# Attention values and their low parts in one stationary tile, with the missing column's product on GpSimd

## What was changed

The stationary tile of the values `va` holds 64 high columns, a column of ones, and the low parts of columns 1 to 63. One pass with `ph` and one with `pl` then stand for the three passes; the low parts' output rows 65 to 127 are brought down by a DMA and added by GpSimd. Column 0's low part has no room: for nine of sixteen chunks a third matmul with a mostly zero tile `vx` makes it, and for seven GpSimd multiplies `ph` by the column and adds up, and one matmul (`fold`) puts the sum into `ps_v`. ScalarE writes the full exponential back into `ps_s` after the rounded one, and VectorE makes the whole of `pl` from PSUM; the next scores wait for that. `qp` is gone: the first pass loads its weights from the queries with a stride of four elements. GpSimd takes over the subtractions for the low parts of queries and keys (`take_low`). The maxima are stored positive, and the rows of `k2` are -1.

```diff
...
+        SUMS = PER - 1
+        NX = 2 * PER - SUMS
+        TAIL = 3
...
-            qp = sb("qp", [P, L], F32R)
...
-            vh = sb("vh", [P, 2, KC, P], F32R)
-            vl = sb("vl", [P, 2, KC, P], F32R)
+            va = sb("va", [P, 2, KC, P], F32R)
+            vx = sb("vx", [P, 2, NX, P], F32R)
+            vl0 = sb("vl0", [P, 2, KC])
+            acc = sb("acc", [P, QB])
+            part = sb("part", [P, 2, QB])
+            accr = sb("accr", [P, 2, QB], F32R)
...
+            def own_product(c):
+                if c == KC - 2:
+                    return NX - 1
+                return c // 2 if c % 2 == 1 else None
+            def sums_before(n):
+                return n // PER * SUMS + sum(own_product(c) is None for c in range(2 * (n % PER)))
...
+                def low_rows(block_):
+                    sp.wait_ge(s["o_ready"], block_ + 3)
+                    if block_ > 1:
+                        sp.wait_ge(s["o_added"], block_ - 1)
+                    sp.dma_start(o_lo[1:DH, block_ % 2], o_all[DH + 1:P, block_ % 2]).then_inc(s[f"o{block_ % 2}_low"], 16)
...
-                    pool.tensor_copy(vh[:, hh, at, 0:DH], vf[:, hh, at]).then_inc(s["vh_ready"], 1)
...
-                    pool.tensor_tensor(vl[:, hh, at, 0:DH], vf[:, hh, at], vh[:, hh, at, 0:DH].bitcast(F32), ALU.subtract)\
+                    pool.tensor_tensor(va[:, hh, at, DH + 1:], vf[:, hh, at, 1:], va[:, hh, at, 1:DH].bitcast(F32), ALU.subtract)\
                         .then_inc(s["v_split"], 1)
...
-                def low_part(g, n):
-                    pool.wait_ge(s["p_ready"], g * SLOTS + (n + 3))
-                    stand_alone(pool, s["turns"])
-                    at = slice(QB, 2 * QB)
-                    pool.tensor_tensor(pl[:, n % NP, at], pf[:, n % NP, at], ph[:, n % NP, at].bitcast(F32),
-                                       ALU.subtract).then_inc(s["pl2_ready"], 1)
+                def first_column(g, hh):
+                    if g > 1:
+                        pool.wait_ge(s["sums"], TAIL + (g - 1) * NQB * SUMS)
+                    pool.wait_ge(s["vh_ready"], g * NQB + NQB)
+                    pool.tensor_tensor(vl0[:, hh].unsqueeze(2), vf[:, hh, :, 0:1], va[:, hh, :, 0:1].bitcast(F32), ALU.subtract)\
+                        .then_inc(s["vl0_ready"], 1)
+                def own_products(g, hh):
+                    pool.wait_ge(s["vl0_ready"], g + 1)
+                    pool.tensor_copy(vx[:, hh, 0:NX - 1, 0:1], vl0[:, hh, 1::2].unsqueeze(2)).then_inc(s["vx_ready"], 1)
+                    pool.tensor_copy(vx[:, hh, NX - 1:, 0:1], vl0[:, hh, KC - 2:KC - 1].unsqueeze(2)).then_inc(s["vx_ready"], 1)
+                def take_low(base, hh, i):
+                    pool.wait_ge(s["cut_ready"], base * NQB + (i + 1))
+                    pool.wait_ge(s[f"low{i % 2}"], base * 64 + 32 * (i // 2))
+                    pool.tensor_tensor(low[:, i % 2], raw[hh][:, i * QB:(i + 1) * QB].bitcast(F32),
+                                       cut[:, i % 2].bitcast(F32), ALU.subtract).then_inc(s["low_ready"], 1)
+                def first_sums(g, hh, n):
+                    qb, c2 = n // PER, n % PER
+                    if n == 0:
+                        pool.wait_ge(s["vl0_ready"], g + 1)
+                    pool.wait_ge(s["p_ready"], g * SLOTS + (n + 1))
+                    for j in range(2):
+                        c = 2 * c2 + j
+                        if own_product(c) is not None:
+                            continue
+                        p = ph[:, n % NP, j * QB:(j + 1) * QB].bitcast(F32)
+                        low0 = vl0[:, hh, c:c + 1].broadcast_to([P, QB])
+                        done = g * NQB * SUMS + sums_before(n) + j
+                        scaled = (g * NQB + qb) * (SUMS - 1) + c // 2
+                        if done > 0:
+                            pool.wait_ge(s["sums"], TAIL + done)
+                        if c == 0:
+                            pool.tensor_tensor(acc[:], p, low0, ALU.mult).then_inc(s["sums"], 1)
+                            continue
+                        add = part[:, scaled % 2]
+                        pool.tensor_tensor(add, p, low0, ALU.mult).then_inc(s["scaled"], 1)
+                        pool.wait_ge(s["scaled"], scaled)
+                        if c < KC - 4:
+                            to = acc[:]
+                        else:
+                            if g * NQB + qb > 1:
+                                pool.wait_ge(s["fold_done"], g * NQB + qb - 1)
+                            to = accr[:, qb % 2]
+                        pool.tensor_tensor(to, acc[:], add, ALU.add).then_inc(s["sums"], 1)
+                def whole(g, qb):
+                    pool.wait_ge(s[f"o{qb % 2}_low"], 16 * ((g * NQB + qb) // 2 + 1))
+                    pool.tensor_tensor(o_st[:, qb % 2], o_lo[:, qb % 2], o_all[0:DH, qb % 2], ALU.add).then_inc(s["o_added"], 1)
...
                 def head(pr, hh, prepare):
                     g, nxt = pr * 2 + hh, pr * 2 + (hh + 1)
                     for n in range(SLOTS):
-                        if n + 1 < SLOTS or prepare:
-                            low_part(g, n + 1)
+                        first_sums(g, hh, n)
+                        if n % PER == 5 and g * NQB + n // PER > 0:
+                            whole((g * NQB + n // PER - 1) // NQB, (n // PER - 1) % NQB)
+                        if not prepare:
+                            continue
+                        i = n - 8
+                        if 0 <= i < 2 * NQB and i % 2 == 0:
+                            take_low(nxt, 1 - hh, i // 2)
                         i = n - SLOTS // 2
-                        if prepare and 0 <= i < 2 * NQB:
+                        if 0 <= i < 2 * NQB:
                             if i % 2 == 0:
                                 split_values(nxt, 1 - hh, pr + hh, i // 2)
                             else:
                                 low_values(nxt, 1 - hh, i // 2)
+                        if i == 2 * NQB:
+                            first_column(nxt, 1 - hh)
+                        if i == 2 * NQB + 1:
+                            own_products(nxt, 1 - hh)
...
+                    every = mx[:, qb % 2].rearrange("p (t k) -> p t k", k=4)
+                    if base * NQB + qb > 0:
+                        dve.wait_ge(s["nm_ready"], base * NQB + qb)
+                    dve.tensor_reduce(mg[:], every, X, ALU.max).then_inc(s["mg_ready"], 1)
+                    if base > 0:
                         dve.wait_ge(s[f"row{qb}"], base * 32)
-                    dve.wait_ge(s["mg_ready"], base * NQB + (qb + 1))
-                    dve.tensor_scalar(nmh[:, qb], mg[:], -1.0, None, ALU.mult).then_inc(s["own"], 1)
-                    dve.wait_ge(s["own"], base * NQB + (qb + 1))
-                    dve.scalar_tensor_tensor(nml[:, qb], mg[:], -1.0, nmh[:, qb].bitcast(F32), ALU.mult, ALU.subtract)\
-                        .then_inc(s["nm_ready"], 1)
+                    dve.tensor_reduce(mh[:, qb], every, X, ALU.max).then_inc(s["mg_ready"], 1)
+                    dve.wait_ge(s["mg_ready"], 2 * (base * NQB + (qb + 1)))
+                    dve.tensor_tensor(ml[:, qb], mg[:], mh[:, qb].bitcast(F32), ALU.subtract).then_inc(s["nm_ready"], 1)
                 def low_part(g, n):
-                    dve.wait_ge(s["p_ready"], g * SLOTS + (n + 3))
-                    at = slice(0, QB)
-                    dve.tensor_tensor(pl[:, n % NP, at], pf[:, n % NP, at], ph[:, n % NP, at].bitcast(F32), ALU.subtract)\
+                    dve.wait_ge(s["p_ready"], g * SLOTS + (n + 1))
+                    dve.wait_ge(s["pf_ready"], g * SLOTS + (n + 1))
+                    if n >= NP or not isinstance(g, int) or g > 0:
+                        dve.wait_ge(s["pv_done"], g * SLOTS + (n + 1))
+                    dve.tensor_tensor(pl[:, n % NP], ps_s[:, n % 2], ph[:, n % NP].bitcast(F32), ALU.subtract)\
                         .then_inc(s["pl_ready"], 1)
...
                 def output(g, qb):
-                    act.wait_ge(s["pv_done"], g * SLOTS + ((qb + 1) * PER + NP))
+                    act.wait_ge(s["fold_done"], g * NQB + qb + 1)
                     act.wait_ge(s[f"o{qb % 2}_out"], g * 64 + (32 * (qb // 2) + 32))
-                    act.activation(o_st[:, qb % 2], ps_v[0:DH + 1, qb % 2], ACT.Copy).then_inc(s["o_ready"], 1)
-
-                def gather_queries(g, hh, half, qb):
-
-                    if qb == 0:
-                        loaded(act, "kq", hh, half, 64)
-                    if not isinstance(g, int) or g > 0:
-                        act.wait_ge(s["u_full"], g * SLOTS + ((qb + 1) * PER - SLOTS))
-                    at = slice(qb * QB, (qb + 1) * QB)
-                    act.activation(qp[:, at].rearrange("d (t p) -> d t p", t=NQB),
-                                   q1[hh][:, at].bitcast(F32).rearrange("d (p t) -> d t p", t=NQB), ACT.Copy)\
-                        .then_inc(s["qp_ready"], 1)
-
```

(115 more changed lines are left out.)

3 lines of the change are left out of this document (removed).

## What the kernel has to compute

```python
H, DH = (16, 64)
scale = 1.0 / np.sqrt(DH).astype(np.float32)
scores = jnp.einsum('bhqd,bhkd->bhqk', q, k) * scale
attn = jax.nn.softmax(scores, axis=-1)
out = jnp.einsum('bhqk,bhkd->bhqd', attn, v)
```

## Where the time went without the edit

| | |
|---|---|
| time, median of 3 runs | 4254.92 us (4253.44 to 4257.21) |
| the profiled execution's own time | 4258.81 us |
| its span in the trace | 4257.0 us |
| TensorE matmul, busy | 3884.0 us (91%) |
| TensorE weight load, busy | 2962.6 us (70%) |
| VectorE, busy | 3592.9 us (84%) |
| ScalarE, busy | 2636.8 us (62%) |
| GpSimd, busy | 2218.4 us (52%) |
| GpSimd subtraction into `pl` (L1592), 1024 times | 1298 ns each |
| VectorE subtraction into `pl` (L1655), 1024 times | 1318 ns each |

### Its profile

One profiled execution on the slowest core, in us unless ns is written; L12 is line 12 of the kernel. 1 busy time (PEld: TensorE's weight loads), 2 busy tenths in 40 slices (PEclk: granted clock), 3 DMA queues, 4 the chain that ended last, 5 costly groups with the idle time before them and its releaser, 6 DMA issues. The chain is left out here.

```text
span 4257.0 us, 54965 instructions
## 1 busy us (share of the span) xinstructions
PE 3884.0 (91%) x17786; PEld 2962.6 (70%) x17786; DVE 3592.9 (84%) x4513; ACT 2636.8 (62%) x3523; POOL 2218.4 (52%) x1841
## 2 busy tenths in 40 slices
PE   7959978869999999999999999999999999989563
PEld 4635535548888888888888888888888888867421
DVE  7845558869999999999999999999999999946521
ACT  6724334347777777777777777777777777732221
POOL 2547756745555555555555555555555555520155
PEclk9969989989999999999999999999999999989676
DMA  7223446842232222332222322224222232046295
GB/s 267 53 60 61 67 105 241 271 128 54 52 77 59 57 56 50 69 69 55 57 51 60 79 53 61 52 52 84 52 59 54 52 74 62 17 152 220 64 250 111
DMA packets 323409, 379.73 MB, mean 89 GB/s; under 512 B 141388, under 2 KB 250769, under 8 KB 310067
## 3 DMA queue, kind: packets, MB, share of 16 engines
q1 hardware_dynamic: 298486, 345.70, 32.2%
q0 software_dynamic: 24640, 30.52, 4.2%
HBM read 232.47 MB, written 117.79 MB: 82 GB/s over the span
## 5 line engine op out<-in xcount | busy, mean ns | idle before, releaser
L1592 POOL TENSOR_TENSOR at_pl<-at_pf,at_ph 128x512 fp32r<-128x512 f32 x1024 | 1328.8, 1298 | 1314.0 <-ACT at_ph L1739 1313.9
L1738 ACT ACTIVATE at_pf<-at_ps_s 128x1024 f32<-128x1024 f32 x1024 | 1051.5, 1027 | 728.2 <-PE at_ps_s L1791 728.2
L1655 DVE TENSOR_TENSOR at_pl<-at_pf,at_ph 128x512 fp32r<-128x512 f32 x1024 | 1349.3, 1318 | 22.3 <-ACT at_ph L1739 22.3
L1637 DVE TENSOR_REDUCE at_mx<-at_ps_u 128x2 f32<-128x1024 f32 x1016 | 1240.1, 1221 | 12.8 <-PE at_ps_u L1775 9.2
L1739 ACT ACTIVATE at_ph<-at_ps_s 128x1024 fp32r<-128x1024 f32 x1024 | 1044.6, 1020 | 0.0
L1807 PE MATMUL at_ps_v<-at_ph,at_vh 128*128 128x512 f32 x2048 | 810.7, 396 | 0.2 <-POOL at_pl L1592 0.2
L1809 PE MATMUL at_ps_v<-at_pl,at_vh 128*128 128x512 f32 x2048 | 808.9, 395 | 0.0
L1808 PE MATMUL at_ps_v<-at_ph,at_vl 128*128 128x512 f32 x2048 | 806.9, 394 | 0.0
L1808 PEld LDWEIGHTS at_ps_v<-at_ph,at_vl 128*128 128x128 f32 x2048 | 388.2, 190 | 91.5
L1807 PEld LDWEIGHTS at_ps_v<-at_ph,at_vh 128*128 128x128 f32 x2048 | 387.4, 189 | 92.3 <-POOL at_pl L1592 0.6
L1809 PEld LDWEIGHTS at_ps_v<-at_pl,at_vh 128*128 128x128 f32 x2048 | 384.9, 188 | 90.2
(11 more groups left out here) (274 smaller groups left out, 4910.3 us busy)
## 6 DMA issues: line engine op xcount, KB each, us to landing
wgu<-Wgu_in SPq DMA_DIRECT2D x64, 384.0 KB, 5.1
qT<-pj_rot SPq DMA_DIRECT2D x32, 512.0 KB, 5.5
vT<-pj_vo SPq DMA_DIRECT2D x16, 1024.0 KB, 5.8
kT<-pj_rot SPq DMA_DIRECT2D x32, 512.0 KB, 3.1
k<-kT SPq DMA_DIRECT2D x32, 512.0 KB, 10.4
q<-qT SPq DMA_DIRECT2D x32, 512.0 KB, 9.4
at_q<-at_low SPq DMA_DIRECT2D x128, 128.0 KB, 2.3
at_vf<-vT SPq DMA_DIRECT2D x32, 512.0 KB, 8.6
```

What stands on the lines that cost most here:

```text
L1592: pool.tensor_tensor(pl[:, n % NP, at], pf[:, n % NP, at], ph[:, n % NP, at].bitcast(F32), ALU.subtract).then_inc(s["pl2_ready"], 1)
L1637: dve.tensor_reduce(mx[:, qb % 2, 2 * i:2 * i + 2], maxima_at(base, j)[:, 0:2], X, ALU.max).then_inc(s["u_max"], 1)
L1655: dve.tensor_tensor(pl[:, n % NP, at], pf[:, n % NP, at], ph[:, n % NP, at].bitcast(F32), ALU.subtract)\
L1738: act.activation(pf[:, n % NP], ps_s[:, n % 2], ACT.Exp, scale=DH ** -0.5)
```

## Expected

GpSimd was to replace TensorE as the attention stage's pace, at 88.6 us a head against 89.1 before. 32 x (88.6 - 89.1) = -16 us, plus 5 us for start and tail, gave 4245 us, range 4120 to 4380.

## On the chip

New time over old: 0.9841, so faster.

| | before | after |
|---|---|---|
| time, median | 4256.07 us (4253.44 to 4265.77) | 4190.17 us (4188.22 to 4193.43) |
| ratio, 95% interval | | 0.9841 (0.9826 to 0.9855) |
| profiled execution, span | 4258.81, 4257.0 us | 4191.36, 4189.6 us |
| GpSimd, busy over the span | 2218.4 us (52%) | 3042.9 us (73%) |
| VectorE, busy over the span | 3592.9 us (84%) | 3392.4 us (81%) |

The account below looks back on a forecast made before the run.

Parts of the forecast that it names:

- TensorE bound the stage, and six matmuls less in a block are worth 5.6 us a head: Attention stage: TensorE sets the pace; 96 matmuls a block become 90, 89.1 us a head become 83.5, 179 us in all.
- this replaces TensorE's 83.5 us as the pace: Attention stage: GpSimd's products, additions and splits sum to 87.6 us a head, 88.6 with uneven load, and set the pace.
- VectorE does not set it: Attention stage: VectorE's 128x1024 products and maxima at 1.22 us each come to 78 us a head, so it isn't the pace.
- 5 us had been allowed: Outside the heads: 5 us added to the forecast time for start and tail.
- The loop from the scores through both exponentials and the subtraction: Attention stage, scores to subtraction: about 4.7 us for two slots, under 5.2 us.
- The strongest way to slower: Broadcast product costs 1.30 us, or strided weight load stalls TensorE: 93.8 us a head, about 4410 us; slower overall 0.43.

## Looking back

### Why the prediction was right, and where it failed

The forecast was a gain that is small: 4245 us from 4255 us, in a range of 4120 to 4380 us, with a chance of 0.50 for faster and 0.43 for slower. The kernel took 4190 us. Direction and range held, the direction on little more than an even bet; the gain was 66 us and not 10 us, and the step that named the new pace failed.

A head of the attention stage has 32 slots of two key chunks, and a slot mostly eleven matmuls, 2.57 us. The small values that keep the exponentials in range, the stabilisers, are made by VectorE once in a block of eight slots, in three steps of 128x4 elements.

**TensorE bound the stage, and six matmuls less in a block are worth 5.6 us a head: held.** A head went from 384 to 360 matmuls of 0.233 us, 179 us over 32 heads. With those matmuls back and GpSimd's sums gone, all else as changed, the kernel took 4295 us, 35 us more than the kernel before measured beside it. So the fewer matmuls are what made the kernel faster, and the moves between the other engines were the price.

**"this replaces TensorE's 83.5 us as the pace", of GpSimd with 87.6 us, taken as 88.6 us a head: this is the step that failed.** GpSimd was busy 2302 of 2695 us of the stage, so 85% of a head of 87.1 us, or 74.4 us. Its waits for its own last result took 0.08 us where 0.18 us had been put in from another pair of instructions, a product 1.04 us where 1.08 us had been estimated. Above all its total decides nothing: with its additions turned into shorter products, which took 8% off its busy time, the kernel took 4199 us, no less than 4190 us. With the same work, and only one 128x4 subtraction of VectorE replaced by a maximum with one input, it took 4128 us. That the head came within 1.5 us of the forecast is chance.

**"VectorE does not set it", by busy time: the sum was near and the conclusion wrong.** The forecast was 78 us a head, from the subtractions into `pl` and the maxima alone; 2532 of 2695 us is 82 us, with the time in which VectorE was held. But the price of the change lies here. VectorE's last step of the stabilisers, a subtraction of 128x4 elements, reads two SBUF tiles, and when it starts during an addition, product or subtraction of GpSimd it ends with it: 682 ns on average, up to 1.1 us, against 162 ns in the kernel with GpSimd's additions left out, where it met none of its operations for more than 0.02 us. The subtraction that frees the PSUM tile of the scores stands behind it in the queue, and TensorE behind that. **This is the main cause of the part of the gain that is missing.** TensorE's head could be 83.9 us (360 x 0.233) and was 87.1 us: 3.2 us a head, 102 us in all. Taking the one subtraction away gave back 62 us of it; leaving GpSimd's additions out, which frees the cut of the queries and keys as well, gave 82 us, and left a head 0.5 us above TensorE's. Some 10 us more went outside the heads (179 - 102 - 66 = 11 us), where 5 us had been allowed; 4 us of it came after the last value matmul of the stage (489.8 against 485.7 us from there to the end).

The kernel before had this price in its trace: its VectorE subtraction of 128x512 with two SBUF inputs took 0.68 us alone and 1.49 us on average beside GpSimd. The forecast priced the operations that took its place, and not the small one that still reads two SBUF tiles.

The Trainium skill, in SBUF — State Buffer, section "Who interferes with whom", says that a VectorE instruction with two SBUF inputs contends with a GpSimd instruction that reads SBUF, that one with a single SBUF input doesn't unless it runs in a mode that uses both ports, as `tensor_scalar` can, and that the one that comes second is blocked fully. The trace agrees: 0.16 and 0.17 us for the one-input maxima beside the addition, 94 two-input subtractions whose median end is 0.02 us after the addition's, and a one-input `tensor_scalar`, the cut, that took 1.04 us in place of 0.42 us. That section would have put the price where it was, had the small operations been looked at and not only the large ones.

**The loop from the scores through both exponentials and the subtraction, two slots long, at 4.7 us under 5.2 us: held, and its slack is what counted.** With the two-input step taken away it took 4.5 us at the median, from the first score matmul to the end of the subtraction. Some 0.5 us of slack was read as "not the bound". Three undisturbed steps of the stabilisers, 0.16 to 0.17 us each, fit into it, as in that kernel the slots behind them take 2.55 to 2.57 us. In the kernel after, the last step at slot 2 lasted 0.9 us longer than undisturbed, and slots 3 and 4 together were 0.8 us too long (3.29 and 2.68 us against 2.57 us), so that the delay went through almost whole.

**The strongest way to slower, a product at full price or a strided load that stalls TensorE: neither came.** The load did get longer, 311 against 189 ns for the loads without a stride. With contiguous weights the kernel took 4186 us, within the noise of 4190 us: the load runs beside the matmul ahead of it, and there was room for it. The Trainium skill, in SBUF — State Buffer, section "Door 1: The DMA port swizzle", says of the memory's 16-byte lines that "each access that crosses to a new line pays a penalty". Float32 elements four apart fall on a new line each; the length of the load agrees, and the runs show that it hardly reached the time.

### What to carry to other kernels

When work is moved to GpSimd, don't only add up its busy time: list every VectorE instruction with two SBUF inputs, or with a duration that has been seen to stretch, however small, and ask what stands behind it in VectorE's queue. A 128x4 operation whose mean is four times its least duration is a sign in the profile, and here taking one such step a block away was worth 62 us, about as much again as the whole change. A busy sum below the pace says nothing where a loop has half a microsecond of slack.

### What the runs showed of the hardware

- A GpSimd product with a broadcast column of one element a partition, 1.04 us for 128x512, held VectorE's two-input subtraction to its end (0.97 us for 128x4) just as the addition of 1.30 us did. That it reads one full tile and not two made no difference to the hold.
- VectorE's subtraction of 128x512 with two SBUF inputs, in the kernel before, took 0.68 us alone and 1.49 us on average beside a GpSimd operation.
- VectorE's 128x1024 subtraction with one input in PSUM and one in SBUF kept 1.22 us beside GpSimd's operations (945 times in the kernel after), and so did its 128x1024 maxima from PSUM.
- A weight load with a stride of four float32 elements took 311 ns, contiguous 188 ns, both beside matmuls that come every 0.233 to 0.238 us. Two of them in a row with the same stride cost TensorE about 0.01 us a slot.
- VectorE's cut of 128x512 words with one SBUF input, 0.42 us alone, was held too (1.04 us on average when it began during an addition), and ended 0.28 us after the addition, at the median.
